# A three-layer feature-interaction kernel: layer 2 gets its own order of tile groups, and transposes, gathers and the dense network move

### What does this kernel compute?

```python
# _L0_rec_ref, x is [1024, 39, 16]; W_i is [39 * Fk, 128]
h = x
for i, S in enumerate([128, 128, 128]):
    Fk = h.shape[1]                       # 39, 64, 64
    Wr = Ws[i].reshape(39, Fk, S)
    out = relu(jnp.einsum('bfd,bgd,fgs->bsd', x, h, Wr) + bs[i][None, :, None])
    if i != 2: h, direct = out[:, :64], out[:, 64:]
    else:      direct = out
    outs.append(direct)
z = jnp.sum(jnp.concatenate(outs, axis=1), axis=-1)       # [1024, 256]
h = jnp.concatenate([z, dense_ctx], axis=1)               # [1024, 272]
h = jnp.maximum(h @ W_top1 + b_top1, 0.0)                 # 512
h = jnp.maximum(h @ W_top2 + b_top2, 0.0)                 # 256
y = h @ W_top3
```

### What was edited?

Layer 2 gets groups of its own: F4 (plain, 3 tiles) opens it, then P4, D4, P5, D5, P6, D6, and F5 (plain, 2 tiles). It has as many tiles of each kind as before. On PE, the transpose of chunk c+2 moves from layer 1 (behind its first group) to layer 2 (behind P4), and its copy on ACT moves there too. GpSimd issues six gathers ahead of layer 2's first low part (four before), none between P4 and P5, and two later on. The seven pieces of the dense network are spread over seven chunks, one in each, between groups of layer 0 on PE. ACT makes one quarter of the turned maps of layer 1 ahead of the last group and three behind it (two and two before).

```diff
--- before.py
+++ after.py
@@ -51,12 +51,14 @@
 
 P1, D1, P2, F1 = Op("pool", 0, 0, 3), Op("dve", 0, 3, 2), Op("pool", 0, 5, 3), Op("plain", 0, 8, 2)
 D2, P3, D3, F2 = Op("dve", 1, 0, 2), Op("pool", 1, 2, 3), Op("dve", 1, 5, 2), Op("plain", 1, 7, 3)
+F4, P4, D4, D5 = Op("plain", 0, 0, 3), Op("pool", 0, 3, 3), Op("dve", 0, 6, 2), Op("dve", 0, 8, 2)
+P5, P6, D6, F5 = Op("pool", 1, 0, 3), Op("pool", 1, 3, 3), Op("dve", 1, 6, 2), Op("plain", 1, 8, 2)
 D0 = Op("dve", 0, 0, 2)
 FA, FB, FC = Op("plain", 0, 2, 2), Op("plain", 0, 4, 2), Op("plain", 0, 6, 1)
 L0_UV = {D0: (1, 1), FA: (0, 0), FB: (0, 2), FC: (1, 3)}
 
-PRODUCTS = ((D0, FA, FB, FC), (P1, D1, P2, F1, D2, P3, D3, F2), (P1, D1, P2, F1, D2, P3, D3, F2))
-MATMULS = ((FA, FB, FC, D0), (D1, P1, F1, P2, D2, F2, D3, P3), (D1, P1, F1, P2, D2, F2, D3, P3))
+PRODUCTS = ((D0, FA, FB, FC), (P1, D1, P2, F1, D2, P3, D3, F2), (F4, P4, D4, P5, D5, P6, D6, F5))
+MATMULS = ((FA, FB, FC, D0), (D1, P1, F1, P2, D2, F2, D3, P3), (F4, D4, P4, D5, P5, F5, D6, P6))
 SPLITS = [sum(op.tiles for op in ops if op.kind != "plain") for ops in PRODUCTS]
 PLAINS = [sum(op.tiles for op in ops if op.kind == "plain") for ops in PRODUCTS]
 SPLIT_AT = (0, SPLITS[0], SPLITS[0] + SPLITS[1])
@@ -208,8 +210,12 @@
         w0b = flat(zs[0:ROWS0, 1])[:, 0:(SPLITS[0] + PLAINS[0]) * S]
         MLP = [(wt1, "wt1"), (wt1d[:], "wt1d"), (wt2, "wt2"), (wt3[:], "wt3"), (bt1[:], "bt1"), (bt2[:], "bt2"),
                (dense, "dense")]
-        MLP_STEP = {BATCH_CHUNKS * (m + 1) + 1: m for m in range(BATCHES - 1)}
         PIECES = T1 + T2 + 1
+        MLP_AT = {BATCH_CHUNKS * (m + 1) + 1 + piece: (m, piece) for m in range(BATCHES - 1) for piece in range(PIECES)}
+
+        def pieces_before(c):
+
+            return sum(step < c for step in MLP_AT)
 
         @block.sync
         def _(sp):
@@ -309,12 +315,12 @@
                 low(1, c, P2)
                 gather(c + 3, range(1, 2))
                 low(1, c, P3)
-                gather(c + 3, range(2, 6))
-                low(2, c, P1)
-                gather(c + 3, range(6, 8))
-                low(2, c, P2)
-                gather(c + 3, range(8, 10))
-                low(2, c, P3)
+                gather(c + 3, range(2, 8))
+                low(2, c, P4)
+                low(2, c, P5)
+                gather(c + 3, range(8, 9))
+                low(2, c, P6)
+                gather(c + 3, range(9, 10))
 
         @block.vector
         def _(dve):
@@ -372,18 +378,31 @@
                 product(0, c, FC)
                 low(0, c, D0)
 
-            def layer12(layer, c):
-                product(layer, c, P1)
-                product(layer, c, D1)
-                product(layer, c, P2)
-                low(layer, c, D1)
-                product(layer, c, F1)
-                product(layer, c, D2)
-                product(layer, c, P3)
-                low(layer, c, D2)
-                product(layer, c, D3)
-                product(layer, c, F2)
-                low(layer, c, D3)
+            def layer1(c):
+                product(1, c, P1)
+                product(1, c, D1)
+                product(1, c, P2)
+                low(1, c, D1)
+                product(1, c, F1)
+                product(1, c, D2)
+                product(1, c, P3)
+                low(1, c, D2)
+                product(1, c, D3)
+                product(1, c, F2)
+                low(1, c, D3)
+
+            def layer2(c):
+                product(2, c, F4)
+                product(2, c, P4)
+                product(2, c, D4)
+                product(2, c, P5)
+                low(2, c, D4)
+                product(2, c, D5)
+                product(2, c, P6)
+                low(2, c, D5)
+                product(2, c, D6)
+                product(2, c, F5)
+                low(2, c, D6)
 
             def sums(c):
                 m, k = c // BATCH_CHUNKS % 2, c % BATCH_CHUNKS
@@ -397,14 +416,14 @@
             dve.wait_ge(w_low, 3)
             layer0(0)
             for c in range(CHUNKS):
-                layer12(1, c)
+                layer1(c)
                 if c + 1 < CHUNKS:
                     layer0(c + 1)
                 if c >= 1:
                     if c // BATCH_CHUNKS >= 2 and c % BATCH_CHUNKS == 1:
                         dve.wait_ge(mlp_done, PIECES * (c // BATCH_CHUNKS - 2) + T1)
                     sums(c - 1)
-                layer12(2, c)
+                layer2(c)
             sums(CHUNKS - 1)
 
         @block.tensor
@@ -451,11 +470,11 @@
                 if m == 0 and piece == 0:
                     pe.wait_ge(mlp_loaded, 16 * len(MLP))
                 if piece == 0:
-                    pe.wait_ge(xt_copied, min(BATCH_CHUNKS * (m + 1) + 4, CHUNKS))
                     pe.wait_ge(r01_summed, BATCH_CHUNKS * (m + 1))
                     pe.wait_ge(r2_summed, BATCH_CHUNKS * (m + 1))
-                else:
+                if m + piece > 0:
                     pe.wait_ge(mlp_copied, PIECES * m + piece)
+
                 if piece < T1:
                     cols = slice(piece * P, (piece + 1) * P)
                     nc.tensor.matmul(out, wt1d[:, cols], dense[:, m * NB:(m + 1) * NB], start=True, stop=False)
@@ -483,26 +502,23 @@
             pe.wait_ge(wp_loaded[1], 16)
             pe.wait_ge(wp_loaded[2], 16)
             for c in range(CHUNKS):
-                m = MLP_STEP.get(c)
-                matmuls(1, c, D1)
-                if c + 2 < CHUNKS:
-                    if c - 1 in MLP_STEP:
-                        pe.wait_ge(mlp_copied, PIECES * (MLP_STEP[c - 1] + 1))
-                    transpose(c + 2)
-                for i, op in enumerate((P1, F1, P2, D2, F2, D3)):
+                for op in MATMULS[1]:
                     matmuls(1, c, op)
-                    if m is not None:
-                        mlp(m, i)
-                matmuls(1, c, P3)
                 if c + 1 < CHUNKS:
                     matmuls(0, c + 1, FA)
-                    if m is not None:
-                        mlp(m, PIECES - 1)
                     matmuls(0, c + 1, FB)
                     matmuls(0, c + 1, FC)
+                if c in MLP_AT:
+                    pe.wait_ge(xt_copied, min(c + 2, CHUNKS))
+                    mlp(*MLP_AT[c])
+                if c + 1 < CHUNKS:
                     matmuls(0, c + 1, D0)
                 for op in MATMULS[2]:
                     matmuls(2, c, op)
+                    if op is P4 and c + 2 < CHUNKS:
+                        if pieces_before(c + 1) > 0:
+                            pe.wait_ge(mlp_copied, pieces_before(c + 1))
+                        transpose(c + 2)
             for piece in range(PIECES):
                 mlp(BATCHES - 1, piece)
 
@@ -609,49 +625,37 @@
             direct0(0).then_inc(acc_copied, 1)
             copy_xt(1)
             for c in range(CHUNKS):
-                m = MLP_STEP.get(c)
                 high(1, c, P1)
                 high(1, c, D1)
                 high(1, c, P2)
                 if c >= 1:
                     out2(c - 1)
-                if c + 2 < CHUNKS:
-                    copy_xt(c + 2)
-                if m is not None:
-                    mlp(m, 0)
                 high(1, c, D2)
-                if m is not None:
-                    mlp(m, 1)
                 high(1, c, P3)
-                if m is not None:
-                    mlp(m, 2)
                 high(1, c, D3)
-                if m is not None:
-                    mlp(m, 3)
-                    mlp(m, 4)
                 if c + 1 < CHUNKS:
                     high(0, c + 1, D0)
-                if m is not None:
-                    mlp(m, 5)
                 src = accumulated(1, c)
                 maps_straight(2, c, src, H)
                 maps_turned(2, c, src, H, range(Q))
-                high(2, c, P1)
                 relu(r01[low_rows, c % 2, :], src, low_rows, 1).then_inc(acc_copied, 1)
-                if m is not None:
-                    mlp(m, 6)
-                high(2, c, D1)
-                high(2, c, P2)
+                high(2, c, P4)
+                high(2, c, D4)
+                if c in MLP_AT:
+                    mlp(*MLP_AT[c])
+                high(2, c, P5)
                 if c + 1 < CHUNKS:
                     src = accumulated(0, c + 1)
                     maps_straight(1, c + 1, src, 0)
-                high(2, c, D2)
-                high(2, c, P3)
+                high(2, c, D5)
+                if c + 2 < CHUNKS:
+                    copy_xt(c + 2)
+                high(2, c, P6)
                 if c + 1 < CHUNKS:
-                    maps_turned(1, c + 1, src, 0, range(0, 2))
-                high(2, c, D3)
+                    maps_turned(1, c + 1, src, 0, range(0, 1))
+                high(2, c, D6)
                 if c + 1 < CHUNKS:
-                    maps_turned(1, c + 1, src, 0, range(2, Q))
+                    maps_turned(1, c + 1, src, 0, range(1, Q))
                     direct0(c + 1).then_inc(acc_copied, 1)
             out2(CHUNKS - 1)
```

### Where does the old version spend its time?

The page is one execution under the profiler, slowest core; times in us unless marked ns, Lnnn a source line. Parts: engine busy times, 40 slices in busy tenths (PEclk is TensorE's granted clock), DMA queues, the critical chain, the costliest instruction groups (busy, mean ns, idle before and its releaser), DMA issues.

```text
span 1406.7 us, 13037 instructions
## 1 busy us (share of the span) xinstructions
PE 1243.6 (88%) x4272; PEld 820.9 (58%) x4272; DVE 1205.5 (86%) x933; ACT 834.8 (59%) x960; POOL 1031.9 (73%) x519
## 2 busy tenths in 40 slices
PE   0679999998999989999999989999899998999977
PEld 0346656665566656566566656666565665665654
DVE  1569999999996999999997799999999699999971
ACT  1355665666664666666656665656666456666651
POOL 7647778877786887787787688788877588774541
PEclk9889999999999999999999999999999999999988
DMA  5764554554445454445544345544554345554100
GB/s 154 161 146 95 123 119 97 111 123 110 95 92 112 85 123 109 95 86 123 121 98 108 78 90 123 121 97 108 123 115 96 79 95 109 123 115 94 31 1 1
DMA packets 78939, 143.64 MB, mean 102 GB/s; under 512 B 45326, under 2 KB 50694, under 8 KB 74775
## 3 DMA queue, kind: packets, MB, share of 16 engines
q1 hardware_dynamic: 68487, 140.16, 44.0%
q0 software_dynamic: 10240, 2.64, 2.6%
q10 hardware_dynamic: 144, 0.01, 0.0%
HBM read 138.50 MB, written 4.26 MB: 101 GB/s over the span
## 4 chain that ended last, share of the span: by engine, by line
PE 70%; ACT 11%; POOL 6%; issue 5%; DMA 4%; DVE 3%; SPq 0%; ACTq 0%; DVEq 0%; POOLq 0%
PE acc L433 18%; PE acc L444 17%; PE acc L446 16%; PE acc L445 16%; ACT hb L538 6%; POOL zl L292 4%; ACT zh L535 3%; DVE zl L364 2%; DMA ly<-x_rows 2%; POOL xg L284 2%; ACT r L538 1%; PE misc L467 1%; DMA xa<-x_rows 1%; PE misc L462 1%; PE misc L461 1%
## 5 line engine op out<-in xcount | busy, mean ns | idle before, releaser
L292 POOL TENSOR_TENSOR zl<-zs,zh 128x1536 fp32r<-128x1536 f32 x192 | 671.2, 3497 | 265.6 <-ACT zh L535 262.8
L444 PE MATMUL acc<-zh,ws 128*128 128x512 f32 (+1 forms) x1024 | 480.0, 469 | 108.3 <-DVE zl L364 100.4
L433 PE MATMUL acc<-zp,wp 128*128 128x512 f32 (+1 forms) x960 | 444.8, 599 | 26.2 <-DVE zp L349 26.2
L445 PE MATMUL acc<-zl,ws 128*128 128x512 f32 (+1 forms) x1024 | 419.0, 409 | 0.0
L446 PE MATMUL acc<-zh,ws 128*128 128x512 f32 (+1 forms) x1024 | 418.5, 409 | 0.0
L284 POOL DMA_INDIRECT xg<-in_table,index x320 | 359.1, 1122 | 75.6 <-issue 68.7
L535 ACT CAST zh<-zs 128x1536 fp32r<-128x1536 f32 x192 | 283.4, 1476 | 173.3 <-PE acc L446 133.4
L354 DVE TENSOR_TENSOR zs<-xa,hb 128x1536 f32<-128x1536 f32 x192 | 335.3, 1746 | 26.3 <-issue 12.7
L364 DVE TENSOR_TENSOR zl<-zd,zh 128x1024 fp32r<-128x1024 f32 (+1 forms) x224 | 273.4, 1220 | 87.4 <-ACT zh L535 86.6
L535 ACT CAST zh<-zd 128x1024 fp32r<-128x1024 f32 (+1 forms) x224 | 226.3, 1010 | 190.8 <-DVE zd L359 189.9
L444 PEld LDWEIGHTS acc<-zh,ws 128*128 128x128 f32 (+1 forms) x1024 | 201.5, 197 | 214.0 <-issue 137.7
(11 more groups left out here) (32 smaller groups left out, 145.8 us busy)
## 6 DMA issues: line engine op xcount, KB each, us to landing
xa<-x_rows SPq DMA_DIRECT2D x128, 640.0 KB, 9.5
ly<-x_rows SPq DMA_DIRECT2D x96, 320.0 KB
lx<-x_rows SPq DMA_DIRECT2D x96, 160.0 KB
xg<-in_table,index POOLq DMA_INDIRECT x320, 3.5
x_rows<-xt SPq DMA_DIRECT2D x64, 40.0 KB, 4.0
wt<-in_wt SPq DMA_DIRECT2D x2, 512.0 KB, 15.9
zp<-in_w SPq DMA_DIRECT2D x1, 960.0 KB, 7.1
wt<-in_w SPq DMA_DIRECT2D x1, 960.0 KB, 9.6
```

Source lines behind the costliest of these rows:

```text
L292: nc.gpsimd.tensor_tensor(zl[:, slot, 0:op.tiles], zs[:, n % POOL_RING, 0:op.tiles], zh[:, slot, 0:op.tiles].bitcast(F32), ALU.subtract).t ...
L433: last = nc.tensor.matmul(out, wp[layer][:, at + j, :], zp[0:rows, n % PLAIN_RING, j, :], start=(first and j == 0), stop=(final and j == o ...
L444: nc.tensor.matmul(out, low, zhj, start=(first and j == 0), stop=False)
L445: nc.tensor.matmul(out, high, zlj, start=False, stop=False)
```

### How fast was the old version?

| what | value |
|---|---|
| median of 3 runs | 1408.79 us (1408.46 to 1410.24) |
| the profiled execution | 1408.48 us, span 1406.7 us |
| PE busy | 1243.6 us (88%) |
| DVE busy | 1205.5 us (86%) |
| POOL busy | 1031.9 us (73%) |
| ACT busy | 834.8 us (59%) |
| mean share of the DMA engines, 100 to 365 us | 0.51 |

### Did it help?

Run time went down by 3.3%.

The kernel after took 1362.62 us (median of 4, 1361.34 to 1366.0) against 1409.51 us before (median of 4): a ratio of 0.9671, 95% interval 0.9659 to 0.9684, or 46.9 us less. The prediction was 1338 us.

The account below looks back on a forecast made before the run. VectorE, with about 38 us of work a chunk, was to bound the kernel, with TensorE nearly full as well. 1409 less 52 (layer 2's order) less 25 (dense network) plus 6 (new waits) gave 1338 us, range 1310 to 1372.

Parts of the forecast that it names:

- the dense network: Dense network's three places: one piece a chunk spares VectorE stops; about 35 us lost, 25 us counted back.
- layer 2's order: Start of layer 2: plain group first lets VectorE regain 1.8 of 2.1 us idle over some 29 chunks, 52 us.
- small new waits: Between two nearly full engines, VectorE and TensorE: 6 us added to the forecast time.
- VectorE's waits of 0.95 and 1.16 us: Waits for ScalarE's high parts: extra 1.7 us product fills the first, split ring freed sooner removes the second.
- slow stretch of TensorE: Start of layer 2: about a dozen matmuls start 0.43 us apart instead of 0.23; most of this goes.
- TensorE's 2.83 us ahead of layer 2: Idle behind maps, high part, low part; goes with a plain group first, with most slow matmuls some 5 us a chunk.
- VectorE takes over: Steady chunk: VectorE, with about 38 us of work, sets the time, so the gain is its own idle time.
- The way to a slower time: Transpose half a chunk later, layer 0 loads queue with layer 1's, VectorE waits some 3 us a chunk; about 1420 us.

### Why was the prediction right in its direction and 25 us too low?

**Main cause.** The kernel became 46.9 us faster, mostly because the dense network was spread: with that part alone the kernel before took 1372.3 us, 36.5 us less. All the rest of the change, on top of it, gave another 9.7 us. I forecast 1338 us as the sum of 25 us from the dense network and 52 us from layer 2's order, less 6 us for small new waits. The first term was 11.5 us too small and the second more than 40 us too large, so that 1362.6 us is inside my range (1310 to 1372) is partly luck.

**The dense network (predicted 25 us, measured 36.5).** That VectorE would no longer be stopped in three places was right, and the size too small. I had taken 10 of 35 us off because "its matmuls still take TensorE's time". They take TensorE's idle time. In the kernel before, the chunk with the network and the next took 47.9 and 43.1 us against 40.06, about 33 us more in three places. Spread out, a chunk with a piece took 39.82 us, only 0.05 us more than one without at full clock: the piece ran inside TensorE's wait ahead of layer 2, which it shortened from 2.83 to 1.08 us. In the kernel before that wait was followed in three of four chunks by a stretch with a granted clock of about 0.60, which costs 0.3 to 0.5 us; in chunks with a piece this came in only one of 20.

**Layer 2's order (predicted 52 us, 1.8 us a chunk).** This term failed. The step was that VectorE would turn 1.8 of its 2.1 us of idle time a chunk into a shorter chunk. With the whole change a chunk without a piece fell from 40.06 to 39.35 us, by 0.71 us, and about 0.3 of that is the clock: chunks at full clock fell from 39.77 to 39.35 us. A chunk with a piece took 39.82 us with the spread network alone and 39.77 us with the whole change, so there the order gained next to nothing. Of what I forecast in detail, VectorE's waits of 0.95 and 1.16 us are gone, and so is nearly every slow stretch of TensorE (which is some eight matmuls long, not the dozen that I read). TensorE's 2.83 us ahead of layer 2 went only in part: in a chunk without a piece it now waits 1.00 us in layer 2, behind the plain group, and 1.33 us at the start of layer 1. And VectorE got a new wait, which I did not look for, though the diff shows it: ScalarE works in a fixed order, and the copy of the transposes now stood ahead of the high parts of P6 and D6. It waited up to 2.1 us for TensorE, 45.9 us in all, and VectorE then waited for D6's high part (1.32 us in a chunk with a piece, 0.55 or 0.91 us in one without, 32.0 us in all, where I had put 6 us for all new waits). That this held the kernel was shown twice: with one map quarter moved out of that stretch of ScalarE's order, the kernel took 1347.5 us, and with TensorE's transposes one group earlier, 1350.2 us, against 1362.6.

**VectorE takes over.** Only partly. I took all its time outside the listed waits for work. Between 200 and 350 us it was busy 140.9 of 150 us before and 144.1 after, so about 2.4 and 1.5 us of a chunk are idle (6.0% of 40.06, 3.9% of 39.35), which includes short gaps that no wait lists. Even with the map quarter moved (1347.5 us, the best time here) it was busy 145.9 of 150 us. No engine is full. The page's chain that ended last runs through TensorE for 50% of the span of the kernel after, GpSimd 17%, ScalarE 12% and VectorE 11% (before: 70, 6, 11 and 3%). I read this as one loop on which the four take turns.

**The transposes and gathers.** I named them only as a risk, and treated layer 2's order as a gain that stands by itself. It does not. With order and spread network but transposes and gathers in their old places the kernel took 1490.7 us; with only the transposes in the old place, 1457.7 us. In those runs TensorE waited at the transpose for the gathers (54.1 and 75.1 us in total, both lines summed), and with the old gathers GpSimd's low parts and the four gathers between them became the chain to the next chunk. Against the spread network alone (1372.3 us), the order without its partners loses 118 us, and the partners win 128 back. The 9.7 us are the small difference of these two.

**The way to a slower time.** "VectorE waits some 3 us a chunk" for layer 0's loads did not come (2.5 us in total), but it was near: with the copy 6.2 us later it waited 4.3 us a chunk and the kernel took 1435.8 us. From these two numbers I estimate a slack of about 1.9 us.

### What carries over to other kernels?

When work moves to another place in an in-order engine's program, ask first what it waits for there and what now stands behind it: a copy of 0.37 us that waits 1.8 us costs whatever comes next. Pieces of a side job belong where the busy engine waits anyway; they are then nearly free (0.05 us here), and TensorE's clock may stay up more often with them (with the network alone spread, in 19 of 20 chunks with a piece against 3 of 10 without). A wait that an edit removes is worth only the distance to the next constraint of the loop, so sum over the loop (here: TensorE, ScalarE, VectorE, GpSimd and back) and not over the wait.

### What did the hardware show that I had not expected?

VectorE's first product of layer 0 has both inputs in SBUF (lx and ly). It took 2.26 us in the kernel after and only 1.23 us with ScalarE's copy of the transposes moved behind its last work of layer 2. The timelines, GpSimd and VectorE, first of the kernel after:

```profile
589.68 3.51 POOL L298 TENSOR_TENSOR zl<-zs,zh 128x1536 fp32r<-128x1536 f32 x1
...
592.02 2.26 DVE L365 TENSOR_TENSOR zd<-lx,ly 120x1024 f32<-120x1024 f32 x1
...
593.35 1.76 POOL L290 DMA_INDIRECT xg<-in_table,index  x1 [0.16 <-issue]
594.20 2.95 DVE L355 TENSOR_TENSOR zp<-lx,ly 120x1024 f32<-120x1024 f32 x3
```

And with the late copy:

```profile
580.01 3.50 POOL L298 TENSOR_TENSOR zl<-zs,zh 128x1536 fp32r<-128x1536 f32 x1
...
586.47 1.23 DVE L365 TENSOR_TENSOR zd<-lx,ly 120x1024 f32<-120x1024 f32 x1 [4.34 <-DMA ly<-x_rows]
```

In the first, GpSimd's subtraction ran until 593.19 and the product ended 1.09 us later, as if it had begun only then; in the second, GpSimd's subtraction had ended at 583.51 and the product ran at once. Products of layers 1 and 2, with one input in PSUM, take 1.22 us beside the same subtractions. The Trainium skill, "SBUF — State Buffer" (Who interferes with whom), says that a VectorE instruction with two SBUF inputs contends with a GpSimd instruction that reads SBUF, and one with a single SBUF input does not; these rows agree. About 1 us a chunk of VectorE's busy time is therefore a wait. The gathers beside the same products took 1.76 and 1.96 us, against 0.94 to 0.96 at nearly all other times. In the kernels before and after the pattern is the same in all chunks but one: the product takes 1.23 us where no subtraction of GpSimd is running at its start, and otherwise ends 1.09 to 1.10 us behind the subtraction's end. No run here was made to isolate this.
